# Second attention layer: bias products of all four heads placed together, next to the weighting of the preceding step

### Which function is being tuned?

```python
def _L1_xattn_ref(query, key, value, ..., key_padding_mask, attn_mask, Wq, bq, ...):
    # B, T, H, D = 2, 512, 16, 16; S = 1024
    q = (query @ Wq.T + bq).reshape(B, T, H, D).transpose(0, 2, 1, 3)
    k = (key @ Wk.T + bk).reshape(B, S, H, D).transpose(0, 2, 1, 3)
    v = (value @ Wv.T + bv).reshape(B, S, H, D).transpose(0, 2, 1, 3)
    scores = jnp.einsum('bhtd,bhsd->bhts', q, k) * D ** (-0.5)
    scores = scores + attn_mask[None, None, :, :]
    scores = jnp.where(key_padding_mask[:, None, None, :], -jnp.inf, scores)
    probs = jax.nn.softmax(scores, axis=-1)
    out = jnp.einsum('bhts,bhsd->bhtd', probs, v)
    return out.transpose(0, 2, 1, 3).reshape(B, T, E) @ Wo.T + bo
```

### Which lines change?

In the second layer the second row product of a step stands directly behind the first, ahead of the scores of head 2, and the bias products of all four heads stand behind the third row product. Behind them comes the weighting of the preceding step, after the transposes of `turn_max` in the two steps of a unit that have them. The first layer is as it was.

```diff
                         head_scores(u, kt, 0)
                         head_scores(u, kt, 1)
                         row.scores(pe, jobs[:1])
-                        head_bias(kt, 0)
-                        head_bias(kt, 1)
+                        row.scores(pe, jobs[1:2])
                         head_scores(u, kt, 2)
-                        row.scores(pe, jobs[1:2])
                         head_scores(u, kt, 3)
                         row.scores(pe, jobs[2:3])
-                        head_bias(kt, 2)
-                        head_bias(kt, 3)
+                        for h in range(HG):
+                            head_bias(kt, h)
                     if u + 1 < NU and kt in (3, 6):
                         turn_max(u + 1, (u + 1) % B, kt // 6)
                     if kt or u:
                         weigh(*divmod(u * KT + kt - 1, KT))
                     row.scores(pe, jobs[3:])
```

### Where does the old version spend its time?

How to read it: one execution, slowest core, us unless ns; L and a number is a source line. 1 busy time by engine, 2 the same in 40 slices (tenths; PEclk the granted TensorE clock), 3 DMA queues, 4 the chain that set the end, 5 groups by cost and what they waited for, 6 DMA issues and landing times. The chain is left out here.

```text
span 1322.2 us, 19362 instructions
## 1 busy us (share of the span) xinstructions
PE 1167.1 (88%) x7120; PEld 716.6 (54%) x7144; DVE 592.9 (45%) x1630; ACT 449.5 (34%) x580; POOL 185.1 (14%) x293
## 2 busy tenths in 40 slices
PE   4897699999976999999956899999997299999993
PEld 2372233333345888888831222223226299999993
DVE  4696377777245111111157576667604411112212
ACT  4803366666632111211121456555572111111110
POOL 1901411221300000000010000000010111111110
PEclk9997799999996999999975799999998599999997
DMA  6647032300215345334228622220003499998943
GB/s 222 150 161 164 6 47 42 47 5 1 96 52 204 57 184 181 137 127 175 63 89 216 98 37 37 37 37 1 2 1 125 150 378 320 316 320 316 321 160 103
DMA packets 94495, 171.39 MB, mean 130 GB/s; under 512 B 8378, under 2 KB 65402, under 8 KB 93515
## 3 DMA queue, kind: packets, MB, share of 16 engines
q1 hardware_dynamic: 90106, 162.16, 41.2%
q0 software_dynamic: 2208, 6.03, 1.6%
q10 hardware_dynamic: 2096, 2.10, 0.5%
HBM read 148.34 MB, written 21.89 MB: 129 GB/s over the span
## 5 line engine op out<-in xcount | busy, mean ns | idle before, releaser
L890 ACT ACTIVATE prob<-st_ps 128x1024 f32<-128x1024 f32 x256 | 260.8, 1024 | 197.0 <-PE st_ps L793 107.7
L153 PE MATMUL s_ps<-k_stack,q_stack 97*128 97x512 bf16 x480 | 194.3, 410 | 24.5 <-DVE mx L168 11.7
L168 DVE CUSTOM_DVE_ANT_0 junk<-s_ps,bias_rows 128x512 f32<-128x512 f32 x240 | 161.8, 690 | 96.7 <-PE s_ps L153 94.6
L168 DVE CUSTOM_DVE_ANT_0 junk<-s_ps,bias_rows,mx 128x512 f32<-128x512 f32 x240 | 175.1, 750 | 63.7 <-PE s_ps L153 61.4
L785 PE MATMUL st_ps<-q_stack,k_stack 100*128 100x512 bf16 x512 | 186.4, 388 | 1.1 <-issue 0.2
L1275 PE MATMUL h_ps<-expert_in,w 128*128 (+1 forms) x704 | 154.9, 382 | 2.2 <-PEq L68 2.2
L153 PEld LDWEIGHTS s_ps<-k_stack,q_stack 97*128 97x128 bf16 x480 | 46.1, 98 | 192.9 <-DVE mx L168 157.5
L1275 PEld LDWEIGHTS h_ps<-expert_in,w 128*128 128x128 f32 (+1 forms) x704 | 132.6, 189 | 22.9 <-issue 2.4
L805 PE MATMUL o_ps<-prob,v_unit 128*32 128x512 f32 x1024 | 141.7, 606 | 0.5 <-ACT prob L890 0.5
L1681 ACT ACTIVATE silu<-gu_ps 128x512 f32<-128x512 f32 x46 | 27.5, 597 | 225.4 <-PE gu_ps L1637 225.4
L1305 ACT ACTIVATE gelu_out<-h_ps 128x256 f32<-128x256 f32 (+1 forms) x88 | 33.7, 383 | 182.0 <-PE h_ps L1275 182.0
(11 more groups left out here) (245 smaller groups left out, 1116.9 us busy)
## 6 DMA issues: line engine op xcount, KB each, us to landing
wg<-in_gateT SPq DMA_DIRECT2D x23, 1024.0 KB, 5.1
wu<-in_upT SPq DMA_DIRECT2D x23, 1024.0 KB, 8.8
wd<-in_downT SPq DMA_DIRECT2D x23, 1024.0 KB, 11.7
w<-in_w SPq DMA_DIRECT2D x16, 1368.0 KB
k_stack<-k_scr SPq DMA_DIRECT2D x96, 128.0 KB, 5.1
w<-in_w SPq DMA_DIRECT2D x8, 1280.0 KB
k_scr<-k_parts SPq DMA_DIRECT2D x12, 512.0 KB, 7.4
q_stack<-q_scr SPq DMA_DIRECT2D x96, 64.0 KB, 5.6
```

Source lines behind the costliest of these rows:

```text
L153: pe.matmul(self.ps[:, j % 2], stack(self.pr.Q[b], MROW, i % 2, h, slice(qt * P, (qt + 1) * P)), stack(self.pr.K[b], MROW, i % 2, h, slice ...
L168: self.pr.nc.vector.tensor_tensor_reduce(out=self.junk[:, j % 2], in0=self.ps[:, j % 2], in1=self.m.bias_rows[:, qt, half * 512:(half + 1) ...
L890: nc.scalar.activation(prob[:, kt % 2, 2 * hp:2 * hp + 2], st_ps[:, 2 * hp:2 * hp + 2], ACT.Exp).then_inc(exp_done, 1)
```

### How long did it take before?

| | before |
|---|---|
| median of 3 runs (lowest to highest) | 1326.33 us (1324.26 to 1327.01) |
| profiled execution, its own time | 1323.9 us |
| its span in the trace | 1322.2 us |
| mean granted TensorE clock | 0.928 of full speed |
| TensorE busy | 1167.1 us, 88% |
| VectorE busy | 592.9 us, 45% |
| ScalarE busy | 449.5 us, 34% |
| bias products of the second layer (L793) | 1024, from 733.1 to 990.8 us |

### What was expected?

TensorE was taken to bound the stage where the change acts. Row-product steps 16 us, last eleven steps 4 us and first eight steps 0 made 20 us more: 1346 us, in 1338 to 1353 us, with chance 0.93 of slower.

### Did it help?

Slower: a run takes 1.4% more time than it did.

The changed kernel takes 1344.92 us (median of 6 runs, 1343.13 to 1348.71) against 1326.67 us before (6 runs). The ratio is 1.0142, with a 95% interval of 1.0123 to 1.0161. It is slower by 18 us.

What follows compares the result with a forecast made beforehand.

Steps and rivals of the forecast that it cites:

- The saving: TensorE, each of 64 steps: one pair of changes between full-width and bias products goes away, about 0.20 us, 12.8 us in all.
- The wait of the row products: 45 steps with four row products: TensorE waits for VectorE to return one of two buffers; 4.26 us a step, 16 us more.
- The last eleven steps: Steps without row products: third score product waits for the second of two back-to-back exponentials; 3.37 us against 3.02, 4 us.
- The first unit: First eight steps of the loop, said to be bound by VectorE: 0 to 1 us more, entered in the sum as 0.
- The sum: Whole kernel: 16 us (row products) + 4 us (last 11 steps) + 0 (first eight steps) = 20 us slower.
- The strongest way to the other side: Row-product buffers come back earlier, waits vanish behind queued work, only the 12.8 us saving is left: 1313.5 us; faster given 0.04.

### Why the prediction came out as it did

The prediction was 1346 us in 1338 to 1353 us; measured were 1344.92 us against 1326.67 us before, a ratio of 1.0142 (1.0123 to 1.0161).

The main cause of the slowdown is that the row products wait for VectorE, which takes each row's maximum from them. They alternate between two buffers, and with all 32-column products gathered at the end of a step, the last row product of one step, two maxima in a chain and the third row product of the next follow each other with too little for TensorE to do meanwhile: 0.58 us from product to maximum, 0.70 and 0.76 us for the maxima, and the third row product starts 2.08 us behind the last of the preceding step. The bias products and the weighting, 2.16 us, come only behind it. A step takes 4.24 us instead of 3.90, 15.0 us over 44 steps. With maxima over a quarter of the columns the new order took 3.84 us a step against 3.90 us in the old order with the same maxima (1321.2 us against 1324.3 us in all, with intervals that overlap). So in the steps with row products the order itself is the better one where VectorE is quick. With full maxima each half of the change alone brings the wait: with only the second row product moved up behind the first the 44 steps grew by 22.6 us and the kernel took 1351.7 us, with only the bias products gathered they grew by 14.1 us and it took 1342.2 us.

- **The saving.** Said was that one pair of changes between full-width and 32-column products goes away in a step, worth 0.20 us. It held: with maxima over a quarter of the columns, the bias products gathered and the second row product in its old place the steps took 3.75 and 3.84 us, of which 0.05 and 0.13 us were still waits, so 3.70 to 3.71 us remain against 3.90. The Trainium skill, page "TensorEngine Tiling (Array Packing)", section "Key Properties", says that changing the tiling mode drains TensorE. The times between starts fit that, though no trace shows the drain itself: 0.31 us from a full-width product to a bias product against 0.22 us to another full-width one, and eight bias products take 0.55 us ahead of a full-width one against 0.44 us ahead of the weighting, which is 32 columns wide like them.
- **The wait of the row products.** Said were 4.26 us a step, 0.36 us more, over 45 steps: 16 us. Measured were 4.24 us, 0.34 us more, over the 44 steps between weightings that lie wholly in that stretch: 15.0 us. The start of the second row product, 1.34 us behind the last of the preceding step, was met. The third was said to wait up to 0.1 us more and waited 0.08. What the account left in the shade is that the second is not the root: with the bias products gathered and the second row product left in its place the steps still took 4.20 and 4.24 us and the kernel 1342.2 us. It is the third row product, behind two maxima, that bounds the step: it starts 2.08 us behind the last of the preceding step, and 2.16 us of work follow.
- **The last eleven steps.** Said were 3.37 us a step by the two exponentials back to back, 4 us in all. The mechanism was right, the size was not: the step took 3.26 us against 3.03, in eight of the eleven steps only, and the last weighting came another 0.55 us later, so the stretch grew by 2.4 us. The mis-sized term of the step is the pair of exponentials. I took 2.05 us from a trace in which the second had its input just in time; where its input has long been ready it starts 0.92 us behind the first, and the pair takes 1.94 us. With the old order in these steps alone the kernel took 1342.4 us and the stretch fell back from 37.7 to 35.3 us.
- **The first unit.** Said were 0 to 1 us for the first eight steps, since VectorE bounds them; they grew by 1.6 us. The reason given holds only in small part: with maxima over a quarter of the columns the old order's first unit became only 2.7 us shorter, 45.9 us against 48.6. Which waits make up the 1.6 us was not taken apart.
- **The sum.** 20 us were forecast. The loop grew by 19.0 us and the medians by 18.3 us. That the sum came so close is in part luck, since two misses cancel: the last steps cost 1.6 us less than the 4 us forecast, and the first unit 1.6 us more than the 0 that went into the sum.
- **The strongest way to the other side**, that the waits vanish behind queued work and only 12.8 us of saving are left, did not happen. It would have needed a VectorE that hands a buffer back before 0.9 us; it took 1.28 us here, and even with maxima over a quarter of the columns the new order kept 0.13 us of waits in a step.

### What carries over to other kernels?

When work for a second engine is spread through a step, ask for each buffer how long that engine has between two uses, before gathering products of one kind for the sake of fewer mode changes: here 0.20 us saved on TensorE needed VectorE to answer in 0.9 us where it takes 1.3. The distance from a product to the start of its reader, the reader's own time and the number of buffers, followed once around the loop, gave the new step to 0.02 us (4.26 us forecast, 4.24 measured). The Trainium skill, page "Perfetto Trace Analysis", section "Optimization Strategy", takes the same gap recurring on the engine that should be saturated as a possible sign of too few buffers. The trace of the changed kernel has such a gap, 44 waits of 0.36 us on average in 181 us, at a pair of buffers. No run had a third buffer, so whether one would have kept the saving is not shown.

### What did the runs show of the hardware?

- Two exponentials over 128x1024 elements start 1.02 us apart where the second's input comes just in time, and 0.92 us apart where it has been ready for long; each is reported as 1.02 us.
- A wait of TensorE is longer than the trace's idle time for it: 0.46 us between the start that was possible and the real one stood as 0.30 us of idle time. With the bias products alone gathered the step was as long as in the changed kernel (4.20 and 4.24 us), and the list of waits gave the row products 4.0 us in 181 us instead of 15.7. Distances between starts are the safer reading.
- Reading 128 instead of 512 columns took a maximum from 0.69 to 0.29 us, or from 0.75 to 0.35 us where it starts from an earlier maximum. The 0.58 us between the start of the row product and the start of the maximum did not change.
